# Routed expert rows split into two groups of two sequences, the first group's tiles laid into the attention timeline

## The chip, the cores and the metric

One NeuronCore of one Trainium2 chip runs the whole program in one launch. The metric is the device time in microseconds, shown as the median of several executions. Beside it stands one profiled execution, whose span runs from its first to its last instruction.

## The reference, cut to what matters

Four sequences of 512 tokens, 128 features. A post-norm attention block (a global causal layer, then a layer with a window of 32 keys, 16 query and 4 key heads of 8) is followed by a mixture of 8 experts with 2 chosen per token and a second layer norm. What is computed behind the attention:

```python
x = _layernorm(x + _L0_attn_ref(x, ...), axis=-1)          # 2048 tokens x 128
logits = xf @ router_w.T                                   # 8 experts
topk_p, topk_i = jax.lax.top_k(softmax(logits), 2); topk_p /= topk_p.sum(-1)
for e in range(8):
    mask = (topk_i == e).any(-1)
    mean_w = (topk_p * (topk_i == e)).sum() / max(mask.sum(), 1)   # one number per expert, over ALL tokens
    h = silu(xf @ gate_w[e].T) * (xf @ up_w[e].T)          # 512 wide
    out = out + mask * (h @ down_w[e].T) * mean_w
x = _layernorm(x + out, axis=-1)
```

The weight of an expert is a mean over all 2048 tokens, so it is known only when the last sequence has been routed.

## The kernel before

**Attention by slots.** The work is an order written out by hand. `TIMELINE` (L74) lists groups of four score tiles ("quads"): ten per sequence for the global layer, two for the local one. Each place of `TIMELINE` is two slots; every engine's program runs through the slot numbers in order, and at each slot does the scores or the exponential of that slot and then the steps of the sequences whose tables name it: `FIRST` and `SECOND` (L1436, L1437: projections, rotation, normalising of the first and second layer), `FINISH` (L1439: from the local attention's outputs to the first layer norm, six steps) and `ROUTE` (L1440: router logits and choice, then ranks). In the last third few scores remain: sequence 3's global scores lie in slots 68 to 87, sequence 2's local ones in 88 to 91, sequence 3's local ones in 102 to 105; the slots between have chain steps only.

**Engines.** Each engine executes its own program in order, and waits are on semaphores. TensorE: `score` L570, `value` L607 (two places behind its scores), the small transposes and projections around them. ScalarE: `exponential` L883, `guess_norm` L893 (logarithm and exponential as a first inverse root), copies out of PSUM. VectorE: `rotate` L1049 and `mean_squares`, `scale` L1075, `normalise` L1119, `residual2` L1142 (sum, statistics), `first_result` L1162, `choose` L1181 (the two experts of each token), `take_ranks` L1201, `place` L1207 (row numbers), `add_weights` L1221. Banks of PSUM are handed on by leases (`Lease`, L165).

**Routing.** GpSimd's `scatter` (L487) writes a sequence's tokens by 8 indirect DMAs (L494) to a DRAM tensor of rows sorted by expert. Behind the last sequence VectorE builds the tables (L1307 to L1346): the counts rounded up to 128 rows, the expert and first row of each of 39 tiles (`TILES`, 128 rows each, the most there can be), and the experts' mean weights `mean_w`.

**Experts.** SyncE loads 512 KB of gate and up weights (L419) and the 128 rows of a tile (L422) into four buffers in rotation. TensorE: `turn_rows` L778 (one transpose), `gate_up` L784 (16 products, L791), `down` L794 (8 matmul records, L800). ScalarE: `silu` L973, `copy_rows` L979. VectorE: `hidden` L1349 (silu times up), `weigh` L1359 (result times `mean_w` plus the row), `keep_ids` L1354 (where the rows go). GpSimd: `place_tile` L500 stores the rows by token and choice. The step of tile i is `advance`: gate and up of i+1, turning of i+2, down of i.

**End.** When every tile is stored SyncE loads the rows of the four sequences (L447), VectorE sums the two rows of each token and takes the statistics (`last_sums` L1394, `last_variance`, `last_root`), ScalarE applies the norm (L1008) and SyncE stores (L450). Each row holds the token itself as well, so the sum is twice the wanted value.

## Time and profile before

| | us |
|---|---|
| median of 3 runs | 420.68 |
| lowest, highest | 419.62, 423.94 |
| profiled execution | 420.54 |
| its span | 418.7 |
| TensorE busy | 306.6 |
| VectorE busy | 203.5 |
| ScalarE busy | 180.3 |
| GpSimd busy | 77.3 |

Times in the profile count from the start of the span. PE is TensorE, DVE VectorE, ACT ScalarE, POOL GpSimd, SPq the DMA queue of SyncE. "L791" is a line of the kernel.

### The profile page before, as it was taken

To read this page: it belongs to the slowest core of one execution; us is meant where nothing else is said; L and a number is where in the kernel's file an instruction comes from. 1 tells how busy PE (TensorE), PEld (TensorE's weight loads), DVE (VectorE), ACT (ScalarE), POOL (GpSimd) and SP (SyncE) were. 2 spreads that over 40 slices of the span, in tenths; PEclk is the share of its full clock that TensorE was granted. 3 is DMA by queue.
4 is the path that set the end of the run, shared out by engine and by line. 5 is a ranking of instruction groups with operands and counts; after the bars stand their busy time and mean duration, and the time that the engine had idled before them with its cause. 6 is when DMAs were issued, how large, how long until landed. Compare 5 with 4: busy or idle time off the path is not lost.

```text
span 418.7 us, 9030 instructions
## 1 busy us (share of the span) xinstructions
PE 306.6 (73%) x3015; PEld 218.3 (52%) x3016; DVE 203.5 (49%) x648; ACT 180.3 (43%) x285; POOL 77.3 (18%) x100
## 2 busy tenths in 40 slices
PE   3189988796988869977745862009999999999700
PEld 2144445344444345543434452008999999999700
DVE  1844084825529551495568355812434444434345
ACT  3087876866565654764331420102323332332305
POOL 7000000000000006000420042520323323333300
PEclk9668999998788986998896575558999999999955
DMA  5999991000000001000000000062767666766163
GB/s 152 265 293 221 212 213 31 0 3 2 0 2 2 2 2 54 2 1 2 28 26 0 2 33 21 27 240 80 229 213 251 239 229 227 243 237 225 68 207 101
DMA packets 39598, 45.86 MB, mean 110 GB/s; under 512 B 3472, under 2 KB 32704, under 8 KB 39440
## 3 DMA queue, kind: packets, MB, share of 16 engines
q1 hardware_dynamic: 36640, 38.06, 33.9%
q0 software_dynamic: 2640, 7.29, 5.1%
q8 instruction: 19, 0.31, 0.3%
q10 hardware_dynamic: 288, 0.11, 0.1%
q14 instruction: 11, 0.09, 0.1%
HBM read 30.25 MB, written 15.20 MB: 109 GB/s over the span
## 4 chain that ended last, share of the span: by engine, by line
PE 32%; DVE 8%; issue 5%; DMA 3%; POOL 3%; ACT 2%; SPq 0%; ACTq 0%; DVEq 0%; POOLq 0%
PE ps_s L791 17%; PE ps_w L800 9%; POOL routed_rows L494 3%; PE ps_w L782 1%; PE ps_o L629 1%; DMA routed_rows<-x,slot 1%; DMA v<-expert_rows 1%; ACT x_in L1008 1%; DMA by_cos<-routed_rows 1%; PE ps_s L591 1%; PE ps_w L682 1%; DVE stats L1398 1%; DMA expert_rows<-probs,idu 1%; DVE x_in L1396 1%; PE ps_s L600 0%
## 5 line engine op out<-in xcount | busy, mean ns | idle before, releaser
L887 ACT ACTIVATE probs<-ps_s 128x1024 f32<-128x1024 f32 x96 | 95.6, 1022 | 56.6 <-PE ps_s L586 35.9
L791 PE MATMUL ps_s<-by_sin,staged 128*128 128x128 f32 x624 | 77.2, 278 | 0.0
L791 PEld LDWEIGHTS ps_s<-by_sin,staged 128*128 128x128 f32 x624 | 73.9, 194 | 0.0
L494 POOL DMA_INDIRECT routed_rows<-x,slot x32 | 31.3, 979 | 227.0 <-DVE slot L1219 138.7
L505 POOL DMA_INDIRECT expert_rows<-probs,idu x39 | 37.3, 957 | 85.7 <-DVE idu L1356 71.4
L1352 DVE TENSOR_TENSOR probs<-probs,ps_s 128x512 f32<-128x512 f32 x39 | 26.8, 688 | 52.6 <-PE ps_s L791 52.6
L975 ACT ACTIVATE probs<-ps_s 128x512 f32<-128x512 f32 x39 | 23.3, 597 | 60.5 <-PE ps_s L791 60.5
L621 PE MATMUL ps_o<-probs,v 128*32 128x256 f32 (+3 forms) x512 | 47.2, 477 | 0.0
L800 PE MATMUL ps_w<-mlp_down_sb,probs 128*128 x312 | 41.9, 277 | 1.0 <-DVE probs L1362 0.7
L800 PEld LDWEIGHTS ps_w<-mlp_down_sb,probs 128*128 128x128 f32 x312 | 37.9, 192 | 1.7 <-issue 1.6
L581 PE MATMUL ps_s<-qT,kT 32*128 32x512 f16 (+3 forms) x256 | 34.3, 328 | 4.8 <-ACT probs L887 4.0
L586 PE MATMUL ps_s<-window_sb,half_sb 128*128 128x128 f16 x256 | 30.1, 233 | 0.0
L1056 DVE TENSOR_TENSOR by_cos<-raw,rope_sb 128x640 f32<-128x640 f32 x8 | 6.6, 825 | 40.5 <-ACT raw L855 40.5
L581 PEld LDWEIGHTS ps_s<-qT,kT 32*128 32x128 f16 x256 | 8.6, 94 | 33.4 <-ACT probs L887 17.6
L586 PEld LDWEIGHTS ps_s<-window_sb,half_sb 128*128 128x128 f16 x256 | 15.2, 101 | 20.3 <-issue 20.3
L981 ACT COPY by_sin<-ps_w 128x128 f32<-128x128 f32 x39 | 10.4, 266 | 35.1 <-PE ps_w L807 19.5
L556 PE MATMUL ps_w<-half_sb,qk 128*128 128x128 f16 x128 | 11.0, 245 | 15.2 <-issue 12.5
L1362 DVE SCALAR_TENSOR_TENSOR probs<-ps_w,mean_w,by_cos 128x128 f32<-128x128 f32 x39 | 13.7, 351 | 15.5 <-PE ps_w L800 15.5
L556 PEld LDWEIGHTS ps_w<-half_sb,qk 128*128 128x128 f16 x128 | 9.0, 111 | 16.9 <-issue 13.5
L541 PE MATMUL ps_w<-wqkv,xT 128*128 128x192 f32 x64 | 15.0, 387 | 2.7 <-DMA xT<-in_x_feat 1.9
L629 PE MATMUL ps_o<-probs,v 128*32 128x128 f32 x256 | 11.7, 345 | 6.3 <-DVE o_sb L1117 6.3
L869 ACT COPY qT<-ps_w 128x1024 f16<-128x1024 f16 x8 | 8.1, 1012 | 18.6 <-PE ps_w L556 18.6
(187 smaller groups left out, 384.5 us busy)
## 6 DMA issues: line engine op xcount, KB each, us to landing
...
```

Source lines behind the costliest of these rows:

```text
L494: nc.gpsimd.indirect_dma_start(rows, bass.IndirectOffsetOnAxis(ap=slot[u][:, k, t:t + 1], axis=0), x1[it * HALVES + u][:, t, :], None).the ...
L505: nc.gpsimd.indirect_dma_start(parts, bass.IndirectOffsetOnAxis(ap=idu[n][:, 0:1], axis=0), ys[n], None).then_inc(placed[n], 16)
L556: last = nc.tensor.transpose(bank[:, 256 * c + P * t:256 * c + P * t + P], flat[:, 2 * n + t, P * c:P * c + P], eye16)
L581: nc.tensor.matmul(ps_s[:, n % 2, 512 * h + off:512 * h + off + width], kT[0][u][rows_j, PAD + P * kt:PAD + P * kt + P], qT[0][u][rows_j, ...
L586: last = nc.tensor.matmul(ps_s[:, n % 2, 512 * h + off:512 * h + off + P], eye16, window_sb[:, P:2 * P], start=False, stop=True, skip_grou ...
L621: last = nc.tensor.matmul(ps_o[32 * j:32 * j + HW, bank, P * kt:S], v1[u][:, kt, j, c % 2, :], probs[(2 * q + j // 2) % PN][:, col:col + w ...
L629: last = nc.tensor.matmul(ps_o[32 * j:32 * j + HW, bank, P * piece:P * piece + P], v2[u][:, piece % 2, 2 * k + piece // 2, j, :], probs[(2 ...
L791: last = nc.tensor.matmul(ps_s[:, turn % 2, col:col + P], staged[turn][:, col:col + P], xsT[turn % 2], start=True, stop=True)
L800: last = nc.tensor.matmul(ps_w[:, 1, 0:D], hid[n][:, P * f:P * f + P], mlp_down_sb[:, bass.ds(e * (FC * D) + f * D, D)], start=(f == 0), s ...
L887: nc.scalar.activation(probs[n % PN][:, :], ps_s[:, n % 2, :], ACT.Exp, scale=SCALE).then_inc(exped.sem, 1)
L975: nc.scalar.activation(sg[n], ps_s[:, n, 0:F], ACT.Silu).then_inc(silu_ready, 1)
L1352: nc.vector.tensor_tensor(hid[n], sg[n], ps_s[:, n, F:2 * F], ALU.mult).then_inc(hid_ready, 1)
```

## The change

The expert rows are kept in two groups, sequences 0 and 1, and sequences 2 and 3, each with its own region, tables and at most 23 tiles, 46 in all. Tables of a group are filled on VectorE at slot `ROUTE[b][3]` of its second sequence: 88 and 116. The first group's 23 tiles are placed in slots 93 to 101 and 106 to 119, behind the chain step of the slot on every engine. The second group's follow behind the slots in a loop like the one before.

As `mean_w` isn't known for the first group, its results are copied unweighted by ScalarE (`copy_result`) and stored; later, during the second group's tiles 28 to 31, VectorE sums the two rows of each token with per-token weights (`own_sums`), and adds the token. The first group uses the PSUM banks of the values for turned rows and results, and score banks for gate and up, by leases. The buffers of the tiles move to others (loaded tokens and features), the choices `sel` and `r_s` are kept per sequence. The loads of sequences 0 and 1 for the sums go out on ScalarE's queue behind tile 24. ScalarE loads a function table whenever the next function is of the other set (`need`). `FINISH` and `ROUTE` have new slots, `add_weights` has a slot of its own.

```diff
-CAP = T + P
-PADROW = E * CAP
-TILES = (2 * T + E * (P - 1)) // P
+GROUPS = 2
+CAP = T // GROUPS + P
+PADROW = GROUPS * E * CAP
+TILES = (2 * T // GROUPS + E * (P - 1)) // P
+ALL = GROUPS * TILES
 STAGES = 4
-assert TILES == 39
+assert TILES == 23
...
-            + [(1, 3, k) for k in range(2)] + [None] * 7)
+            + [(1, 3, k) for k in range(2)] + [None] * 9)
 ORDER = [quad for quad in TIMELINE if quad is not None]
+VALUES_AT = {i + (2 if i < 50 else 1): quad for i, quad in enumerate(TIMELINE) if quad is not None}
+TILE_SLOTS = [*range(93, 102), *range(106, 120)]
+SLOTS = 122
+assert len(TILE_SLOTS) == TILES
...
-        flat_cos, flat_sin = (t[:, :, :, :].rearrange("p t h d -> p (t h d)") for t in (by_cos, by_sin))
-        xs = [flat_cos[:, ROW * n:ROW * n + ROW] for n in range(STAGES)]
-        xsT = [flat_sin[:, P * n:P * n + P] for n in range(2)]
+        te_order = sb("te_order", [P, ALL])
+        xs = [xT[0][n // 2][:, ROW * (n % 2):ROW * (n % 2) + ROW] for n in range(STAGES)]
+        xsT = [xT[0][n][:, 2 * ROW:2 * ROW + P] for n in range(2)]
         idu = [sb(f"idu{n}", [P, 1], U32) for n in range(STAGES)]
-        ys = [probs[4][:, P * n:P * n + P] for n in range(STAGES)]
-        sg = [probs[n][:, 0:F] for n in range(2)]
-        hid = [probs[2 + n][:, 0:F] for n in range(2)]
+        ys_sb = sb("ys_sb", [P, STAGES * P])
+        ys = [ys_sb[:, P * n:P * n + P] for n in range(STAGES)]
+        sg = [xT[0][2 + n][:, :] for n in range(2)]
+        hid = [x_in[n][:, :, :].rearrange("p t d -> p (t d)") for n in range(2)]
+        ys_copied = sem("ys_copied")
...
-        fin_z = x_in
+        fin_z = [probs[n][:, 0:S].rearrange("p (t d) -> p t d", d=D) for n in range(2)] + x_in[2:4]
...
+            def free_rows(i):
+                if not isinstance(i, int) or i - STAGES >= TILES:
+                    sp.wait_ge(ys_ready, i - (TILES + STAGES - 1))
+                else:
+                    sp.wait_ge(xs_turned, i - (STAGES - 1))
+                    sp.wait_ge(ids_kept, i - (STAGES - 1))
...
-                sp.wait_ge(ys_ready, i - (STAGES - 1))
+                free_rows(i)
...
-                sp.wait_ge(scattered[u].sem, scattered[u].per * PASSES)
+                sp.wait_ge(scattered[u].sem, scattered[u].at(1, 0))
             for n in range(STAGES):
                 load_tile(row_of(n), n)
-            with sp.Fori(1, TILES // STAGES) as k:
+            for i in range(STAGES, TILES):
+                load_next(i, i % STAGES)
...
+            sp.wait_ge(tables, 4)
+            for i in range(TILES, TILES + STAGES):
+                e = expert_of(i)
+                sp.wait_ge(up_ready, i - (STAGES - 1))
+                load_experts(e, i % STAGES)
+            for u in range(HALVES):
+                sp.wait_ge(scattered[u].sem, scattered[u].at(2, 0))
+            for i in range(TILES, TILES + STAGES):
+                row = row_of(i)
+                free_rows(i)
+                load_tile(row, i % STAGES)
...
-            for b in range(B):
+                sp.wait_ge(placed[n], 16 * ((ALL + STAGES - 1 - n) // STAGES))
+            for b in range(HALVES, B):
...
+                if isinstance(i, int) and i < TILES:
+                    pool.wait_ge(ys_copied, i + 1)
+                else:
+                    pool.wait_ge(ys_ready, i - (TILES - 1))
...
+            for slot_no in range(SLOTS):
+                for b in range(B):
+                    if slot_no == ROUTE[b][1]:
+                        scatter(b // HALVES, b % HALVES)
+                if slot_no in TILE_SLOTS:
+                    i = TILE_SLOTS.index(slot_no)
+                    place_tile(i, i % STAGES)
...
-                pe.wait_ge(exped.sem, exped.at(0, max(n - 1, 0)))
+                ring[n % 2].wait_free(pe)
...
+                ring[n % 2].lend(exped, 0, n + 1)
...
+                if not isinstance(i, int) or i >= TILES:
+                    pe.wait_ge(xsT_ready, i)
+                    bank = ps_w[:, 0, 0:P]
+                else:
+                    o[0].wait_free(pe)
+                    o[0].lend(Event(xsT_ready, 0), 0, i + 1)
+                    bank = ps_o[:, 0, 0:P]
+                nc.tensor.transpose(bank, xs[turn][:, 0:D], eye_sb[:, :]).then_inc(xs_turned, 1)
...
+                if isinstance(i, int) and i < TILES:
+                    ring[i % 2].wait_free(pe)
+                    ring[i % 2].lend(Event(hid_ready, 0), 0, i + 1)
...
+            def first_tile(i, group):
+                if i == TILES * group:
+                    pe.wait_ge(tables, 2 * group + 2)
+                    turn_rows(i, stage(i))
+                    turn_rows(i + 1, stage(i + 1))
+                    gate_up(i, stage(i))
+
+            def tile(i):
+                first_tile(i, 0)
+                if i + 1 < TILES:
+                    gate_up(i + 1, stage(i + 1))
+                if i + 2 < TILES:
+                    turn_rows(i + 2, stage(i + 2))
+                down(i, i % 2)
+
+            for n in range(SLOTS):
+                i, side = divmod(n, 2)
+                quad = TIMELINE[i]
+                if quad is not None:
+                    score(2 * quads_to[quad] - 2 + side)
+                if side == 1 and i in VALUES_AT:
+                    value(quads_to[VALUES_AT[i]] - 1)
+                for work in beside:
+                    work(n)
+                if n == TILE_SLOTS[0]:
+                    pe.wait_ge(loaded["mlp"], 16)
+                if n in TILE_SLOTS:
+                    tile(TILE_SLOTS.index(n))
...
+            def need(which):
+                if held[0] != which:
+                    load_tables(act, which)
+                held[0] = which
...
             def route(b, steps):
...
-                    if n == steps[1]:
+                    if n == steps[2]:
                         weight_ratio(it, u)
...
+            def copy_result(i, n):
+                act.wait_ge(y_ready, i + 1)
+                if i >= STAGES:
+                    act.wait_ge(placed[n], 16 * (i // STAGES))
+                nc.scalar.copy(ys[n], ps_o[:, 1, 0:D]).then_inc(ys_copied, 1)
+
+            def first_tile(i):
+                need(SILU_SET)
+                copy_rows(i, i % 2)
+                copy_rows(i + 1, (i + 1) % 2)
+                silu(i, i % 2)
+
+            def tile(i):
+                if i == 0:
+                    first_tile(0)
+                if i + 1 < TILES:
+                    need(SILU_SET)
+                    silu(i + 1, (i + 1) % 2)
+                if i + 2 < TILES:
+                    copy_rows(i + 2, i % 2)
+                copy_result(i, i % STAGES)
...
+            for i in range(TILES, FIN_LOADS):
+                follow(i, i % 2)
+            for n in range(STAGES):
+                act.wait_ge(placed[n], 16 * ((TILES + STAGES - 1 - n) // STAGES))
+            for b in range(HALVES):
+                act.dma_start(fin_y[b], parts[2 * S * b:2 * S * (b + 1), :].rearrange("(t p k) d -> p t k d", p=P, k=2)).then_inc(fin_loaded[b], 16)
+            for i in range(FIN_LOADS, PLAIN):
...
+            def fill_tables(chain, group):
+
+                own, at = chain, TILES * group
+                count, tiles, starts = c_f[0], c_f[1], c_f[2]
+                base = expert_sb[:, 0:E]
+                own.step(nc.vector.scalar_tensor_tensor(out=count[:, :], in0=run[:, 0, :], scalar=-float(group * E * CAP), in1=base,
+                                                        op0=ALU.add, op1=ALU.subtract))
+                if group == 0:
+                    own.do(nc.vector.tensor_copy(count_1[:, :], count[:, :]))
+                    own.do(nc.vector.tensor_scalar(run[:, 0, :], base, float(E * CAP), None, ALU.add))
...
+            def tile(i):
+                if i == 0:
+                    hidden(0, 0)
+                    keep_ids(0, 0, 1)
+                if i + 1 < TILES:
+                    hidden(i + 1, (i + 1) % 2)
+                    keep_ids(i + 1, (i + 1) % STAGES, (i + 1) // STAGES + 1)
...
+                    if n == steps[2]:
                         add_weights(chain, it, u)
+                    if n == steps[3] and u == HALVES - 1:
+                        fill_tables(chain, it)
...
+            def own_weights(own, b):
+                for k in range(2):
+                    own.do(nc.vector.tensor_tensor(r_t[k][:, :, :], sel[b][k][:, :, :], mean_w[0][:, :].unsqueeze(1).broadcast_to((P, QT, E)), ALU.mult))
+                own.sync()
+                for k in range(2):
+                    own.do(nc.vector.tensor_reduce(own_w[b][:, k, :].rearrange("p (t o) -> p t o", o=1), r_t[k][:, :, :], AX.X, ALU.add))
+                own.sync()
+
+            def own_sums(own, b, tiles):
+                dve.wait_ge(fin_loaded[b], 16)
+                for k in range(2):
+                    for t in tiles:
+                        own.do(nc.vector.scalar_tensor_tensor(out=fin_z[b][:, t, :], in0=fin_y[b][:, t, k, :], scalar=own_w[b][:, k, t:t + 1],
+                                                              in1=(fin_z[b][:, t, :] if k else x1[b][:, t, 0:D]), op0=ALU.mult, op1=ALU.add))
+                    own.sync()
+                for t in tiles:
+                    own.do(nc.vector.bn_stats(stats[:, QT * b + t, :], fin_z[b][:, t, :]))
...
+                if i == FIN_LOADS:
+                    own_weights(own, 0)
+                    own_weights(own, 1)
+                if i >= PLAIN - 2 * HALVES:
+                    piece = i - (PLAIN - 2 * HALVES)
+                    own_sums(own, piece // 2, range(2 * (piece % 2), 2 * (piece % 2) + 2))
...
-            last_sums(0)
-            last_sums(1)
             last_variance(0)
+            last_root(0)
             last_sums(2)
-            last_root(0)
             last_sums(3)
...
-FINISH = {0: (46, 48, 58, 60, 61, 64), 1: (70, 72, 78, 80, 81, 84), 2: (94, 95, 97, 98, 99, 102), 3: (108, 110, 111, 112, 113, 114)}
-ROUTE = {0: (67, 70), 1: (88, 90), 2: (104, 106), 3: (115, 116)}
+FINISH = {0: (46, 48, 58, 60, 61, 64), 1: (69, 71, 75, 78, 80, 81), 2: (93, 95, 96, 97, 98, 102), 3: (105, 107, 108, 109, 110, 112)}
+ROUTE = {0: (67, 70, 70, 70), 1: (83, 85, 88, 88), 2: (103, 105, 105, 105), 3: (113, 115, 120, 116)}
+PLAIN = 32
+FIN_LOADS = 25
```

## Rows read from the trace of the kernel before

**Rows 1.** The page, 40 slices of 10.5 us: TensorE busy, its granted clock.
```profile
PE   3189988796988869977745862009999999999700
...
PEclk9668999998788986998896575558999999999955
```

**Rows 2.** Windows: busy us by engine (PE, PEld, DVE, ACT, POOL), clock, DMA.
```profile
203.70:230.20 26.50, 13.66 (x137) 10.53 (x138) 17.97 (x49) 6.62 (x12) 7.21 (x8) 0.84 0.07 21
230.20:242.40 12.20, 9.40 (x93) 4.78 (x97) 4.39 (x23) 5.19 (x8) 0.00 (x0) 0.50 0.01 2
242.40:267.00 24.60, 10.37 (x103) 8.33 (x103) 13.87 (x74) 4.24 (x8) 9.15 (x10) 0.64 0.08 26
...
289.00:395.10 106.10, 105.13 (x933) 104.33 (x931) 44.40 (x114) 33.23 (x75) 35.42 (x37) 1.00 0.65 218
```

**Rows 3.** Chain that ended last: start, us, what; first and last tile.
```profile
289.07 0.89 PE ps_w L800 x8
289.97 1.79 PE ps_s L791 x16
...
395.12 1.17 PE ps_w L800 x8
```

**Rows 4.** Timeline, ACT, exponential of slot 81: start, us, what.
```profile
178.20 1.04 ACT L887 ACTIVATE probs<-ps_s 128x1024 f32<-128x1024 f32 x1
```

**Rows 5.** Timeline, DVE, 180 to 200: residual, root, copy, logits, end of choice.
```profile
180.82 0.69 DVE L1147 TENSOR_TENSOR z<-ps_w,x_both 128x512 f32<-128x512 f32 x1
...
183.36 0.25 DVE L1045 SCALAR_TENSOR_TENSOR t_a<-inv,ms 128x84 f32<-128x84 f32 x1
...
188.62 0.67 DVE L1117 COPY o_sb<-ps_o 128x512 f32<-128x512 f32 x1
...
196.71 0.19 DVE L1179 COPY lg<-ps_w 128x32 f32<-128x32 f32 x1 [3.90 <-PE ps_w L682]
...
199.67 0.19 DVE L1199 TENSOR_TENSOR sel<-sel 128x32 f16<-128x32 f32 x1
```

**Rows 6.** Timeline, PE: queries' transpose, first local scores of sequences 2 and 3.
```profile
187.18 1.67 PE L556 MATMUL ps_w<-half_sb,qk 128*128 128x128 f16 x16 [2.25 <-issue]
...
193.07 0.59 PE L591 MATMUL ps_s<-half_sb,window_sb 128*128 128x512 f16 x2 [0.72 <-DVE kT L1112]
...
230.16 1.01 PE L591 MATMUL ps_s<-half_sb,window_sb 128*128 128x512 f16 x2 [0.72 <-DVE kT L1112]
```

**Rows 7.** Timeline, DVE: copy of slot 92; first and last step of the tables.
```profile
203.72 0.69 DVE L1117 COPY o_sb<-ps_o 128x512 f32<-128x512 f32 x1
...
266.16 0.16 DVE L1312 TENSOR_TENSOR c_f<-run,expert_sb 128x8 f32<-128x8 f32 x1
...
273.06 0.18 DVE L1341 TENSOR_SCALAR te_order<-c_r 128x39 f32<-128x39 f32 x1
```

**Rows 8.** Chain that ended last: scatter (first, last), row load, first turning.
```profile
265.21 0.97 POOL routed_rows L494
...
274.48 4.22 DMA routed_rows<-x,slot
...
279.52 3.35 DMA by_cos<-routed_rows
...
283.00 0.46 PE ps_w L807
```

**Rows 9.** Timeline, DVE: rotation begins, normalising behind the squares.
```profile
213.96 0.82 DVE L1056 TENSOR_TENSOR by_cos<-raw,rope_sb 128x640 f32<-128x640 f32 x1 [3.00 <-ACT raw L855]
...
218.49 0.36 DVE L1132 RECIPROCAL rden<-ps_w 128x32 f32<-128x32 f32 x1
```

**Rows 10.** Timeline, ACT: table load.
```profile
262.69 1.28 ACT L162 ACT_TABLE_LOAD   x1
```

**Rows 11.** Timeline, DVE: first sum and last variance of the end.
```profile
403.74 0.69 DVE L1396 TENSOR_TENSOR x_in<-v 128x512 f32<-128x512 f32 x1 [6.98 <-DMA v<-expert_rows]
...
411.84 0.64 DVE L1404 BATCH_NORM_AGGREGATE fin_mv<-stats 128x2 f32<-128x6 f32 x8
```

277 lines of the change are left out of this document (135 added, 142 removed).

## The prediction

> **What bounds the kernel now.** I read first the forty slices of the page [rows 1]: TensorE is nearly full up to the middle, thin in slices 18 to 26, where its granted clock too is down to 5 to 7 tenths, and full again in the experts' stage. Then the busy time by stretch [rows 2]: from 203.7 to 267 us TensorE works 13.66 + 9.40 + 10.37 = 33.4 of 63.3 us while the last sequences' chain runs alone; from 289 to 395 it is busy 105.1 of 106.1 us. The chain of waits [rows 3] says the same: per tile 1.79 us gate and up, 0.89 us down, some 0.1 us turning, a period of (395.12 - 289.07)/38 = 2.79 us. So there are two limits in a row: a chain of small steps through three engines, then TensorE. Around both lies what neither fills: 267 to 289 (scatter, tables, loads, first tile) and 395.1 to 418.7 (last sums). The profiled execution took 420.54 us for a span of 418.7: I add 1.8 to spans; the median shown is 420.68, the same within 0.1.
>
> **What the change moves.** 39 tiles become 2 x 23 = 46: seven more, 7 x 2.79 = 19.5 us of TensorE. 23 of them (64.2 us) go between chain steps, where TensorE had 30 us free in 203.7 to 267 and nothing to do up to 283. Were nothing lost, 64.2 us would leave the end, 19.5 are in it already, and much of the rest overfills the gap: the result hangs on the waits. I walk the slots in the order of each engine's program.
>
> **Slots 81 to 91.** The finish of sequence 1 moves three slots forward (its root from 84 to 81, its routing from 88/90 to 83/85). ScalarE ends slot 81's exponential at 179.2 [rows 4] and then waits for the variance, which VectorE makes in 180.82 to 183.3 behind the rotation [rows 5]; so it stands until 183.4, and slot 82's exponential starts at 183.8. VectorE then runs the first result (1.9 us), scale (183.36 to 188.62: 5.3 us), the copy of outputs (0.7): 191.7. Only then the choice (196.71 to 199.9: 3.1 us), which TensorE awaits in slot 85 with its ranks: 194.9 to 195.3. Its queries' transpose of slot 86, before at 187.18, comes at 196.5, and from there to slot 88's scores it took 5.9 us, of which 0.6 was a wait for the moved work [rows 6]: some 5.3 now, 201.8 in place of 193.07, 8.7 late. Slots 88 to 91 took until 202.8, just before the copy of slot 92 [rows 7]; their TensorE work (four scores of 1.0 to 1.6 us, two value products) is 7.5 us and the waits for routing among them are gone: 209.3. **+6.5 us.**
>
> **The tables and the first tile.** In slot 88 VectorE has the weights (ratio at 204.1, 1.4 us) and the whole table fill (266.16 to 273.24, 7.1 us [rows 7]), which stood alone before; its seven passes over 312 columns shrink to 184, some 0.9 less, two copies more: 6.2 us. The copy of sequence 3's outputs (slot 92) is queued behind both and starts at 211.7 instead of 203.72. The scatter is no limit: slots at 196.9, 0.8 to the first issue, 9.3 to the eighth [rows 8], landed by 209.5. The tables stood at 273.14, the first row load left at 279.52, behind four expert loads and a short wait for the scatter, and landed 3.35 us later [rows 8]: some 9 us in all without that wait, 211.5 + 9 = 220.5. TensorE has done slot 92 and the turning of slot 93 by 215.6 and waits 4.9 us, the chain behind it. Then the start-up: from first turning to first down product 283.00 to 289.07, 6.1 us with its waits [rows 3, 8], and the down product 0.9: tile 0 ends at 227.5. Bounds: 3.6 us at the full clock, 6.1 as the row has it; TensorE stood before it in both, so I take the row.
>
> **Slots 94 to 101.** Eight tiles 22.3 us. The chain's TensorE work is the 13.66 of [rows 2] less 2.8 done before tile 0, less 1.5 for the half clock it partly had: 9.4. Waits: the down product of tile i needs the hidden product that VectorE makes at tile i-1's place. In slot 96 rotation and squares (213.96 to 218.45, 4.5 us) and the normalising (1.65 us) lie ahead of it [rows 9]: TensorE waits 2.7. In slot 98 scale 5.3 and residual with variance 2.5 lie ahead, and ScalarE's root comes behind a table load (1.28 us [rows 10]): two tiles hide some 5.5 of about 10.3, wait 4.8. Sum 39.2: 266.7. Bounds 31.7 (none shows) and 46 (each wait twice).
>
> **Slots 102 to 105** are the 12.2 us of 230.2 to 242.4, at 0.50 of the clock throughout [rows 2]; coming from dense tiles I take 1.5 off: 277.4.
>
> **Slots 106 to 119.** Fourteen down products and turnings but thirteen gate and up parts: 14 x 2.79 - 1.8 = 37.3. Chain on TensorE: 10.37 at a mean clock of 0.64, at full clock about 6.2. Waits: first result before its turning 1.1, table fill of the second group 2, small ones 1: 4. So TensorE is through at 324.9. GpSimd's queue matters more: the scatter of sequence 3 stands in slot 115 ahead of tile 18's store. Nine tiles (25.1), the chain's 6.2 and 1.8 of the waits bring the ranks to 310.5; slots and issue 2.2, eight scatters 10.1, the store 0.2 and 2.4 to land: 325.4. The last keep-ids and the last copy of results wait for that buffer; ScalarE's ratio, and so the weights, for the copy: table load 1.28, ratio 0.2, weights 1.4, sum 0.3, product of ones 0.6: 329.2. Then 6.1 to the first down product of group two: 335.3.
>
> **Group two and the end.** 22 x 2.79 = 61.4: 396.7; the finished sequences' sums (two plain passes and statistics per piece, some 2.2 us beside VectorE's 1.3 us per tile of 2.79) pile up for four tiles, mostly inside a slack of 2 us: +0.3. The end before: 395.12 to 418.7, 23.6 us. From the first sum (403.74) to the last variance (411.84) went 8.1 us [rows 11]; with two sequences it is two sums, 3.3 us, so 4.8 leave, and 0.9 I take for two loads in place of four (between 0 and 1.9, half of their 3.8 us). So 17.9: span 414.9, time 416.7, rounded **417**: 0.9% under the median.
>
> **ScalarE's switches.** The new program has eight more table switches; the row shows 1.28 us for one [rows 10], with no instruction behind it for 19 us, so its full price isn't in the trace. Five of them stand where others wait (slots 98, 102, 112, 120 and the first tile of group two). If a switch held the engine as long again, 5 x 1.28 = 6.4 us more: span 421.3, **423**. The Trainium skill, ScalarE: Activation LUTs, What ACT_TABLE_LOAD costs, states that a drain of about 1.38 us comes with each load and that functions should be batched by set; by it an estimate would be 6.9 more. No run here shows it yet.
>
> **The rivals.**
> - *The waits are hidden.* If VectorE's long passes fall beside gate and up parts and the chain's own matmuls run at full clock, then 7.5, 4 and 2.5 us go: **403**. For it: TensorE's queue always holds a tile. Against: one in-order engine has both the chain pass and the hidden product, in that order.
> - *The clock stays low between steps* (the other side). The stretch 203.7 to 230.2 had 0.84 and the next 0.50 [rows 2], after waits of 5 us; the new order keeps waits of 4.9, 4.8 and 5 us. The same two products of a local score took 0.59 us at 193.07 and 1.01 at 230.16 [rows 6], 1.7 times, so a tile would take about 4.8 in place of 2.79, +2.0. At 6.5 such tiles **430**; from 3.7 tiles on the kernel is slower by over 1%. Against: dense tiles ran at 1.00 throughout.
> - *The switches cost double*: 423. For it speaks no row, against it none.
> - *The change doesn't do what it says*: rows come so late that the tiles stand behind the chain, not in it. Then 19.5 are added and 5.7 saved: **434**.
>
> **How the numbers follow.** Forecast 0.40 (412 to 422), waits hidden 0.25, clock 0.22, switches 0.08, no overlap 0.05. A measurement tells about 1% from no change, that is 416.5 and 424.9. Faster: 0.25 and 0.17 of the forecast's, 0.42; same: 0.23 and the switches, 0.31; slower: 0.27. The range 403 to 430 reaches both rivals.
>
> **What would show it.** Steps right: ScalarE idle some 4 us after slot 81's exponential; the copy of slot 92 near 212; first turned tile near 220; TensorE waiting for VectorE's hidden product about 3 and 5 us around slots 97 and 99; the second group's first down product near 335; 18 us from the last down product to the end. Wrong: a granted clock under 0.9 between 227 and 325; that second start before 325 or after 345; table loads longer than 1.3 us in what waits behind them.

## The result, and the profile after

The changed kernel took 438.77 us (median of 4 runs), the kernel before on the same chip 422.22: ratio **1.0365, 95% interval 1.0305 to 1.0425**. Timed again later on another chip it gave 1.0374 (1.0310 to 1.0439). It is 3.7% slower; the prediction was 417.0, 0.9% faster, with a range to 430. Both the side and the range were missed. The measured time is also above the 434 that the rival without any overlap gave. The profiled execution took 439.83 us, its span is 438.0.

The slices of the page after, to be held against [rows 1]:

```profile
PE   3289988886987869769559768699897489999920
PEclk9985899999998989957759998789998698999975
```

The gap of slices 18 to 26 is gone: TensorE is busy 5 to 9 tenths there, and the clock's long dip to 5 to 7 tenths has become many short ones, which reach on into the tiles (slices 26, 31, 33). The stretches, as in [rows 2] (us from and to, length, then busy us of PE, PEld, DVE, ACT, POOL, granted clock, DMA share and GB/s), cut at the copy of slot 92, the first down product, slot 102, the last tile of group one, the first and the last down product of group two:

```profile
184.00:203.70 19.70, 13.60 (x93) 7.48 (x93) 13.06 (x57) 8.37 (x12) 3.45 (x4) 0.57 0.04 12
203.70:231.70 28.00, 17.14 (x183) 12.39 (x184) 10.05 (x44) 8.05 (x12) 4.23 (x5) 0.70 0.33 111
231.70:273.60 41.90, 33.24 (x303) 31.77 (x302) 23.06 (x62) 17.01 (x37) 7.67 (x8) 0.96 0.39 131
273.60:339.30 65.70, 56.85 (x524) 51.56 (x521) 31.87 (x136) 27.34 (x57) 28.35 (x30) 0.87 0.47 145
339.30:351.70 12.40, 6.88 (x40) 6.50 (x39) 3.47 (x17) 4.76 (x8) 1.38 (x2) 0.72 0.30 100
351.70:419.70 68.00, 63.85 (x541) 62.26 (x540) 33.20 (x98) 19.41 (x43) 20.47 (x22) 0.97 0.60 200
```

The waits that the prediction named are in the timeline, at their places. ScalarE behind slot 81, then the table fill's last step and the copy of slot 92 behind it, then TensorE's waits in slot 92, at the first tile, in slots 97, 99 and 103 and at the switch of groups; the number in brackets is the idle time just before, with what ended it:

```profile
185.24 0.20 ACT L972 ACTIVATE ln_s<-ln_s 128x4 f32<-128x4 f32 x1 [4.17 <-DVE ln_s L1267]
```

```profile
213.83 0.17 DVE L1380 TENSOR_SCALAR te_order<-c_r 128x23 f32<-128x23 f32 x1
214.03 0.69 DVE L1224 COPY o_sb<-ps_o 128x512 f32<-128x512 f32 x1
```

```profile
214.78 1.97 PE L685 MATMUL ps_w<-eye_sb,o_sb 128*128 128x128 f32 x8 [5.04 <-DVE o_sb L1224]
224.59 0.45 PE L810 MATMUL ps_o<-eye_sb,xT 128*128 128x128 f32 x1 [4.93 <-DMA xT<-routed_rows]
249.54 0.66 PE L696 MATMUL ps_w<-eye_sb,on 128*128 128x128 f32 x4 [2.79 <-DVE on L1241]
264.15 1.60 PE L837 MATMUL ps_o<-mlp_down_sb,x_in 128*128 x8 [4.70 <-DVE x_in L1386]
278.57 1.11 PE L712 MATMUL ps_w<-eye_sb,x 128*128 128x128 f32 x4 [3.18 <-DVE x L1278]
332.22 1.42 PE L837 MATMUL ps_o<-mlp_down_sb,x_in 128*128 x8 [2.16 <-DVE x_in L1386]
344.49 0.60 PE L875 MATMUL ps_w<-c_f,ones_sb 128*128 128x8 f32 x2 [5.07 <-DVE c_f L1482]
```

The waits of 2.7 and 4.8 us forecast around slots 97 and 99 came out at 2.79 and 4.70. The second ended as forecast, with VectorE's hidden product (L1386). The first ended with the normalised outputs (L1241), a step of the chain: its size was right, and what it waited for was not. Two of the three signs of being wrong came too: the granted clock from 227 to 325 us was 0.89, and group two's first down product came at 351.65. What was forecast too short stands between the waits:

| step of the walk | forecast us | after | missed by |
|---|---|---|---|
| start to the exponential of slot 81 (same in [rows 4]) | 178.2 | 180.05 | 1.9 |
| to the scores of slot 88 | 23.6 | 24.1 | 0.5 |
| to the copy of slot 92 | 9.9 | 9.9 | 0 |
| to the first turned tile | 8.8 | 10.6 | 1.8 |
| to the first down product | 6.1 | 7.1 | 1.0 |
| to the scores of slot 102 | 40.1 | 41.9 | 1.8 |
| slots 102 to 105 | 10.7 | 13.6 | 2.9 |
| slots 106 to 119 | 47.5 | 52.1 | 4.6 |
| to the first down product of group two | 10.4 | 12.3 | 1.9 |
| 22 tiles | 61.7 | 67.2 | 5.5 |
| tail | 17.9 | 19.2 | 1.3 |

The misses add up to 23.1, the 438.0 us measured less the 414.9 forecast, but for rounding. No single step explains them; nearly every one was forecast too short.

In group two the place is plain. The dense period is 2.79 us still (354.44 to 357.23), then a tile's rows come late, and the next gate and up part takes 3.58 us for 1.95:

```profile
354.44 1.06 PE L837 MATMUL ps_w<-mlp_down_sb,x_in 128*128 x8
...
357.23 1.06 PE L837 MATMUL ps_w<-mlp_down_sb,x_in 128*128 x8
358.12 1.95 PE L822 MATMUL ps_s<-xT,staged 128*128 128x128 f32 x16
361.80 0.33 PE L810 MATMUL ps_w<-eye_sb,xT 128*128 128x128 f32 x1 [1.73 <-DMA xT<-routed_rows]
362.65 1.15 PE L837 MATMUL ps_w<-mlp_down_sb,x_in 128*128 x8 [0.52 <-issue]
363.64 3.58 PE L822 MATMUL ps_s<-xT,staged 128*128 128x128 f32 x16
```

ScalarE had issued the two loads of 512 KB for the sums of sequences 0 and 1 at 354.78. In the windows around them the DMA engines are full:

```profile
352.00:356.00 4.00, 4.00 (x38) 4.00 (x37) 2.02 (x6) 0.98 (x3) 0.96 (x1) 1.00 0.26 87
356.00:360.00 4.00, 4.00 (x37) 3.88 (x35) 2.18 (x11) 1.46 (x3) 1.31 (x2) 1.00 0.94 320
358.00:362.00 4.00, 2.27 (x20) 2.02 (x18) 2.33 (x12) 0.60 (x1) 0.96 (x1) 1.00 1.04 384
```

**Reading executions against each other.** Up to slot 68 every kernel here runs the same work, yet the exponential of slot 68 began at some 147 to 158 us and that of slot 80 at 172.2 to 184.7, from one trace to the next. Behind it the traces repeat well: from that exponential to the end the first trace of the changed kernel shows 259.2 us and its second 259.1 (single stages inside it differ by up to 3 us). Below, "behind slot 80" is that stretch; the kernel before has 241.9 (418.7 less 176.8), from the one trace that there is of it. The times tell less: the changed program gave ratios of 1.0365, 1.0374 and 1.0303 in three comparisons (the third is the run below that meant to load each set twice), so that 0.7% between runs of different comparisons says nothing. Two of the traces below (tables in slot 102, and the same set loaded twice) are of executions over 1.5% longer than the fastest of their kernel, and only distances behind slot 80 are read from them.

### The profile page after: what moved, and what is told of

The parts are those of the page before. It is cut to its first block, busy times and chain, and to the rows that moved or that the text cites. A ratio compares the mean times of both kernels' runs of the same rounds, so it can differ in the third digit from the quotient of the medians.

```text
span 438.0 us, 9361 instructions
## 1 busy us (share of the span) xinstructions
PE 337.0 (77%) x3190; PEld 248.0 (57%) x3191; DVE 212.9 (49%) x699; ACT 202.7 (46%) x330; POOL 83.6 (19%) x107
## 4 chain that ended last, share of the span: by engine, by line
PE 33%; DVE 10%; DMA 5%; ACT 3%; issue 3%; SPq 1%; ACTq 0%; DVEq 0%; POOLq 0%
PE ps_s L822 17%; PE ps_w L837 5%; PE ps_o L837 4%; DMA xT<-routed_rows 2%; DMA expert_rows<-ys_sb,idu 2%; DMA v<-expert_rows 1%; ACT L167 1%; PE ps_o L667 1%; PE ps_w L593 1%; PE ps_w L810 1%; PE ps_w L720 1%; PE ps_o L810 1%; PE ps_s L628 1%; DVE sq L1360 1%; DVE x_in L1386 0%
## 5 line engine op out<-in xcount | busy, mean ns | idle before, releaser
L822 PE MATMUL ps_s<-xT,staged 128*128 128x128 f32 x736 | 99.3, 294 | 0.6 <-ACT xT L1052 0.6
L822 PEld LDWEIGHTS ps_s<-xT,staged 128*128 128x128 f32 x736 | 94.9, 209 | 1.2 <-ACT xT L1052 0.8
L535 POOL DMA_INDIRECT expert_rows<-ys_sb,idu x46 | 44.1, 959 | 135.3 <-ACT ys_sb L1058 62.9
L1386 DVE TENSOR_TENSOR x_in<-xT,ps_s 128x512 f32<-128x512 f32 x46 | 31.5, 686 | 62.6 <-PE ps_s L822 60.8
L1047 ACT ACTIVATE xT<-ps_s 128x512 f32<-128x512 f32 x46 | 27.5, 598 | 59.5 <-PE ps_s L822 59.4
L837 PE MATMUL ps_o<-mlp_down_sb,x_in 128*128 x184 | 26.0, 287 | 7.4 <-DVE x_in L1386 6.9
L623 PE MATMUL ps_s<-window_sb,half_sb 128*128 128x128 f16 x256 | 30.9, 239 | 0.0
L837 PEld LDWEIGHTS ps_o<-mlp_down_sb,x_in 128*128 128x128 f32 x184 | 23.7, 201 | 8.1 <-issue 8.1
L837 PE MATMUL ps_w<-mlp_down_sb,x_in 128*128 x184 | 24.9, 278 | 2.4 <-issue 0.8
L837 PEld LDWEIGHTS ps_w<-mlp_down_sb,x_in 128*128 128x128 f32 x184 | 22.4, 192 | 3.5 <-issue 3.4
L593 PE MATMUL ps_w<-half_sb,qk 128*128 128x128 f16 x128 | 11.9, 260 | 11.5 <-issue 10.3
L1058 ACT COPY ys_sb<-ps_o 128x128 f32<-128x128 f32 x23 | 6.2, 268 | 25.2 <-PE ps_o L837 22.4
L593 PEld LDWEIGHTS ps_w<-half_sb,qk 128*128 128x128 f16 x128 | 10.4, 120 | 12.8 <-issue 10.9
L667 PE MATMUL ps_o<-probs,v 128*32 128x128 f32 x256 | 11.2, 330 | 6.9 <-DVE o_sb L1224 6.0
## 6 DMA issues: line engine op xcount, KB each, us to landing
routed_rows<-pad_rows SPq DMA_DIRECT2D x8, 1206.0 KB, 20.4
mlp_down_sb<-in_down_t POOLq DMA_DIRECT2D x1, 2048.0 KB, 14.3
x_in<-in_x_tok SPq DMA_DIRECT2D x4, 256.0 KB, 4.5
xT<-in_x_feat SPq DMA_DIRECT2D x4, 256.0 KB, 6.0
```

The source lines that it names most:

```text
L535: nc.gpsimd.indirect_dma_start(parts, bass.IndirectOffsetOnAxis(ap=idu[n][:, 0:1], axis=0), ys[n], None).then_inc(placed[n], 16)
L593: last = nc.tensor.transpose(bank[:, 256 * c + P * t:256 * c + P * t + P], flat[:, 2 * n + t, P * c:P * c + P], eye16)
L623: last = nc.tensor.matmul(ps_s[:, n % 2, 512 * h + off:512 * h + off + P], eye16, window_sb[:, P:2 * P], start=False, stop=True, skip_grou ...
L667: last = nc.tensor.matmul(ps_o[32 * j:32 * j + HW, bank, P * piece:P * piece + P], v2[u][:, piece % 2, 2 * k + piece // 2, j, :], probs[(2 ...
L822: last = nc.tensor.matmul(ps_s[:, turn % 2, col:col + P], staged[turn][:, col:col + P], xsT[turn % 2], start=True, stop=True)
L837: last = nc.tensor.matmul(bank, hid[n][:, P * f:P * f + P], mlp_down_sb[:, bass.ds(e * (FC * D) + f * D, D)], start=(f == 0), stop=(f == F ...
```

## The experiments

**One part undone at a time.** The finish and routing of sequence 1 in the slots of the kernel before, with the first group's tables moved from slot 88 to 90:

```diff
-FINISH = {... 1: (69, 71, 75, 78, 80, 81), ...
-ROUTE = {... 1: (83, 85, 88, 88), ...
+FINISH = {... 1: (70, 72, 78, 80, 81, 84), ...
+ROUTE = {... 1: (88, 90, 90, 90), ...
```

> The changed kernel with the finish and the routing of sequence 1 back in the slots of the kernel before (70 to 84, 88 and 90) and the first group's tables in slot 90. Theory (each small term of the walk was sized too low, the wait that the moved finish makes is one of them): ScalarE's 4.2 us of waiting after slot 81 goes, the copy of slot 92 comes at about 210 instead of 214.0 us, the first turned tile at about 219 instead of 224.6; 434 us, 1.1% under the changed kernel. Rival (the seven extra tiles and the clock are the whole loss): the chain takes the time back later, 438 to 439 us.

435.41 us, ratio to the kernel before 1.0239 (1.0166 to 1.0313); 256.0 us behind slot 80, 3.2 less. The copy of slot 92 came at 209.7 and the first turned tile at 220.0. Part of that is the earlier start of this execution (slot 80 at 176.3, changed 178.8); counted from slot 80 they are 2.0 and 2.1 us earlier than in the changed kernel's first trace and 0.9 and 0.5 than in its second. So the moved finish costs something, but most of the gain did not come where the theory put it: the table fill still stands ahead of the copy.

All tiles of group one in slots 106 to 128:

```diff
-TILE_SLOTS = [*range(93, 102), *range(106, 120)]
+TILE_SLOTS = list(range(106, 129))
```

> The changed kernel with the first group's 23 tiles in slots 106 to 128, one after the other, in place of 93 to 101 and 106 to 119; nothing else moved. Theory (in slots 93 to 101 a tile fills little of the chain's gaps, since engines take their work in order, while the switch to group two stands open for 12.3 us at the end): slots 92 to 105 take 39 us as before the change, slot 106 begins near 253 us, the 23 tiles and the chain's rest take 78, the tables, the weights and the scatter of group two lie under tiles, so that its first down product comes 3 us behind the last tile's, near 334 instead of 351.7; 420 us, 4% under the changed kernel, about the kernel before. Rival 1 (padding alone is the loss; tiles do the same good in any slot): 438, the same. Rival 2 (the fewer tiles in the chain, the less is hidden, as the change intends): 9 tiles leave the gaps of slots 93 to 101, 12 to 16 us are added, 452.

434.57 us, ratio 1.0230 (1.0176 to 1.0284), 254.5 behind slot 80. Rival 2, on which the change rests, fell: taking nine tiles out of the gap made the kernel 4.7 us shorter, not 12 longer. My 420 was too low. I had left out the first tile's start-up (turned at 256.9, first down product 264.1), and group two's first down product came 7.3 us behind the last tile's, not 3.

The same with the old finish, tables in slot 102, weights in slot 118:

> The kernel with the tiles in slots 106 to 128, and besides the finish and routing of sequence 1 in the old slots, the first group's tables in slot 102 (behind the chain's long steps) and the second group's weights in slot 118. Theory: the copy of slot 92 comes at 204 us as in the kernel before, slot 106 begins at 243 to 245, the first turned tile is not late, for the tables are 10 us earlier than slot 106; 410 to 413 us, 2 to 3% under the kernel before, 1.5 to 2% under the one with the late tiles alone. Rival (padding): seven tiles more than before cost 19.5 us, the gap of 16 us before the first tile is saved and nothing else: 424 or more.

433.16 us, ratio 1.0111 (1.0060 to 1.0163), 254.6 behind slot 80. The theory's 410 to 413 was missed by over 20 us; the rival's 424 or more holds. The copy of slot 92 is back at the old distance (27.0 us behind slot 80; before 26.9). With the old finish and the tables in slot 90 it was 33.3, so the fill ahead of it accounts for 6.3 us, about its own length (6.2). But first turning came 50.1 us behind that copy. I put that down to slot 102's tables, which now stand on the path of slots 102 to 105.

The loads of the sums in four pieces, one for each of four tiles:

```diff
-            for b in range(HALVES):
-                act.dma_start(fin_y[b], parts[...]...).then_inc(fin_loaded[b], 16)
             for i in range(FIN_LOADS, PLAIN):
+                if i - FIN_LOADS < 2 * HALVES:
+                    b, first = (i - FIN_LOADS) // 2, 2 * ((i - FIN_LOADS) % 2)
+                    act.dma_start(fin_y[b][:, first:first + 2], lines[:, first:first + 2]).then_inc(...)
                 follow(i, i % 2)
```

> The changed kernel with the two loads of 512 KB each for the sums of sequences 0 and 1 cut into four of 256 KB, one ahead of each of four tiles. Theory (the two loads take all the DMA engines for some 3 us, a tile's rows come late, TensorE waits 1.7 us and the next tiles run at the half clock, 4 us in all): 435 us, 0.9% under the changed kernel, and no wait of TensorE for rows near 361. Rival (the lost time there is the clock's own or the sums' on VectorE): 438 to 439, the same.

435.31 us, ratio 1.0228 (1.0151 to 1.0305), 255.9 behind slot 80. From the first to the last down product of group two it is 64.9 us, and 64.0 to 65.5 in the other traces with 23 tiles a group and split loads; the traces with whole loads have 66.6 to 70.3 for the same tiles. The same two tiles now, with the rows in time and no half clock behind them:

```profile
356.40 1.15 PE L838 MATMUL ps_w<-mlp_down_sb,x_in 128*128 x8
357.39 1.95 PE L823 MATMUL ps_s<-xT,staged 128*128 128x128 f32 x16
359.38 0.33 PE L811 MATMUL ps_w<-eye_sb,xT 128*128 128x128 f32 x1
360.23 1.15 PE L838 MATMUL ps_w<-mlp_down_sb,x_in 128*128 x8 [0.52 <-DVE x_in L1389]
361.22 1.95 PE L823 MATMUL ps_s<-xT,staged 128*128 128x128 f32 x16
```

**No overlap at all.** Group one's 23 tiles behind the chain, in slots 122 to 144:

> The changed kernel with all 23 tiles of the first group behind the chain, in slots 122 to 144: nothing of them is laid between chain steps. Theory (the gap between chain steps is latency, which queued tiles stretch about as much as they fill it): the chain ends near 278 us, 23 tiles and the start-up take 70, group two follows with no switch to wait for; 436 to 442 us, within 1% of the changed kernel. Rival (the tiles laid in the gap are hidden, as the change means them to be, and only padding and clock spoil it): some 30 us of TensorE's free time is no longer used, 460 us or more.

445.34 us, ratio 1.0470 (1.0405 to 1.0534), 263.5 behind slot 80: 4.3 us longer than changed, near the 436 to 442 of the theory and far from the rival's 460. In the same comparison the changed program took 438.69, 6.7 less. So the whole overlap is worth some 4 to 7 us. This run with the changed one prices it stage by stage (windows: without tiles from the copy of slot 92 to the exponential of slot 102, from there to the first turned tile, from there to the last down product; then the first of these stretches with nine tiles in it):

```profile
218.80:250.60 31.80, 17.49 (x155) 12.77 (x156) 17.98 (x49) 6.57 (x13) 0.00 (x0) 0.66 0.23 76
250.60:281.90 31.30, 17.68 (x172) 11.82 (x171) 15.07 (x76) 8.24 (x16) 7.69 (x8) 0.61 0.05 18
281.90:353.60 71.70, 68.05 (x573) 67.37 (x569) 26.91 (x91) 26.75 (x69) 28.03 (x29) 0.93 0.67 209
...
214.00:275.30 61.30, 46.49 (x415) 42.57 (x415) 26.19 (x69) 22.61 (x46) 8.16 (x9) 0.84 0.41 137
```

Nine tiles stretch the first from 31.7 to 61.3 us: they cost 29.6 us (30.9 by the second trace, 62.6 us). TensorE stands idle 14.3 us in it without tiles and 14.8 with them, so its idle time did not shrink. The 29.6 are more than the 9 x 2.79 = 25.1 us that nine tiles take in the dense stage, but they also hold the wait of 4.93 us for the first tile's rows and its start-up, 7.1 us from first turning to first down product (9.9 where the tiles stand behind the chain). Without that wait, and with the start-up counted as one period, 20.4 are left: some 4 to 5 us of the nine tiles are hidden, and the wait for the rows spends them again.

From slot 102's exponential to the end of the steps it is 31.4 without tiles and 62.9 with fourteen (to the last down product), which would take 39.1 alone: 7.6 us are hidden there (10.7 by the second trace, 59.8 us). In all, 23 tiles with their start-up take 71.7 us behind the chain and add 29.6 + 31.5 = 61.1 laid into it: 10.6 us are hidden. Of these the switch to group two takes 4.5 back: from the last down product of group one to the first of group two it is 8.9 us without overlap and 13.4 with it, where TensorE waits 5.07 us ahead of the product of the weights.

**The price of padding.** The first eight tiles of group two are computed a second time at the end:

```diff
+AGAIN = 8
-ALL = GROUPS * TILES
+ALL = GROUPS * TILES + AGAIN
```

> The changed kernel with eight tiles more at its end: the first eight of group two are computed and stored a second time (the same values to the same rows). It prices a tile of padding in the last stage. Theory (TensorE bounds it: 2.79 us a tile before, and 0.26 more where loads and the clock disturb it): +22.3 to +24.4 us, 461 to 463 us, so that the seven tiles of the change cost 19.5 to 21.4. Rival (the end is bound by transfers or by VectorE's sums, which a tile more doesn't touch): under +15 us, 454 or less.

460.48 us, ratio 1.0833 (1.0767 to 1.0899), just under the 461 to 463 expected; 280.2 behind slot 80, 21.0 more, 2.6 us a tile (2.7 by the times, beside 438.69 for the changed program in the same comparison). Then 20 tiles a group; the three left out of each hold no token with these inputs, while 23 is what the worst routing needs:

```diff
-TILES = (2 * T // GROUPS + E * (P - 1)) // P
+TILES = 20
-TILE_SLOTS = [*range(93, 102), *range(106, 120)]
+TILE_SLOTS = [*range(93, 102), *range(106, 117)]
```

> The changed kernel with 20 tiles a group in place of 23 (slots 93 to 101 and 106 to 116, then 20 in group two): the three left out of each group hold no token with these inputs. Theory (padding is a term of its own, as dear among chain steps as at the end, 2.5 to 2.8 us each): 15 to 17 us less than the changed kernel beside it, ratio to the kernel before 0.995 to 1.003: 40 tiles in two groups then take what 39 took in one, and the laying of 20 of them into the chain is worth nothing net. Rival 1 (padding in the first group is hidden in the chain's gaps): 8 us less, 1.015 to 1.02. Rival 2 (the waits and the clock are the loss, not the padding): the same as the changed kernel.

429.27 us, ratio 1.0126 (1.0015 to 1.0237), beside 1.0374 of the changed kernel in the same comparison. 248.3 behind slot 80, 10.9 us less for six tiles, between the theory's 15 to 17 and the 8 of rival 1. The timeline around its switch of groups shows where the rest stays: eight scatters (L523), the tile stores (L534) behind them, the weights, the row loads, and TensorE idle 6.17 and 8.63 us.

```profile
323.57 0.96 POOL L523 DMA_INDIRECT routed_rows<-x,slot  x1 [0.30 <-issue]
...
331.98 0.60 PE L874 MATMUL ps_w<-c_f,ones_sb 128*128 128x8 f32 x2 [6.17 <-DVE c_f L1481]
332.52 0.95 POOL L523 DMA_INDIRECT routed_rows<-x,slot  x1 [0.30 <-issue]
333.78 0.96 POOL L534 DMA_INDIRECT expert_rows<-ys_sb,idu  x1 [0.30 <-issue]
...
339.31 4.09 SPq L429 DMA_DIRECT2D xT<-routed_rows  x4
341.20 0.45 PE L809 MATMUL ps_w<-eye_sb,xT 128*128 128x128 f32 x1 [8.63 <-issue]
```

The last tile of group one ends 13 us earlier, its last down product 146.6 us behind slot 80 in place of 159.5; group two's first turning comes only 3.0 earlier, 163.2 in place of 166.2 (the second trace of the changed kernel has 156.6 and 164.9). With the tiles spread among its steps the chain of sequence 3, its scatter in GpSimd's queue and its weights set the start of group two, not TensorE. The three tiles fewer in group two gave the other 8 us.

**The parts together.** Late tiles, old finish, tables in slot 100 (`ROUTE[1] = (88, 90, 90, 100)`), routing of sequence 2 in slots 106 and 108, split loads:

> The tiles in slots 106 to 128 with the old finish of sequence 1, and now the first group's tables in slot 100 (behind the copy of heads, where the chain waits for exponentials), the routing of sequence 2 in slots 106 and 108 (under tiles), the second group's weights in slot 120 again, and the split loads. Theory (the walk's terms add: with the tables in slot 102 the chain from the copy of slot 92 to the first turned tile took 50.1 us, where 38.7 plus some 4 of waiting are there without them): first turned tile 43 to 45 us behind the copy of slot 92, 2 us less behind the loads; ratio to the kernel before 0.99 to 1.00. Rival (padding alone: seven tiles cost 19.5 us, the gap gives 16 back, the rest is fixed): 1.01, as with the tables in slot 102.

429.31 us, ratio 1.0162 (1.0086 to 1.0238), 251.9 behind slot 80; first turning 45.0 us behind the copy of slot 92. The theory's 0.99 to 1.00 was missed; the rival's 1.01 is nearer. It is 7.3 us less than changed, while late tiles, old finish and split loads alone gave 4.7, 3.2 and 3.3, 11.2 together: the gains add up in part only. First turning, counted from slot 80, moved from 77.1 us with the tables in slot 102 to 74.2. The kernel stays slower than the one before. With 20 tiles a group:

> The best placement so far (tiles from slot 106 on, old finish of sequence 1, tables in slot 100, routing of sequence 2 under tiles, split loads) with 20 tiles a group, slots 106 to 125. Theory: 1.016 less 15 to 17 us, ratio to the kernel before 0.975 to 0.985, so that the change's idea pays some 2% once its padding is gone. Rival (the placement's gain and the padding's are the same idle time, and don't add): 0.995 or more.

**414.91 us, ratio 0.9804 (0.9730 to 0.9879)**: faster than both kernels, 236.1 behind slot 80, and 15.8 less than with 23 tiles, 2.6 each. It holds only where no group needs more than 20 tiles. The kernel before kept its 39 tiles, the most that any routing needs, in this comparison. What it would gain by leaving out its own empty tiles was not measured, so the 2% are not shown to come from the overlap.

**ScalarE's switches.**

> The changed kernel with each of ScalarE's nine table switches in the slots and ahead of the tiles loading its set twice. Theory (a switch holds the engine for its 1.28 us and no more, and four or five of them stand where TensorE or the chain waits): +4 to +7 us, 443 to 446 us. Rival 1 (a switch also holds the engine a second time as long, as the rival of the prediction had it): +10 to +13 us, 449 to 452. Rival 2 (all switches are hidden by the tiles on TensorE): 438 to 440, the same.

438.69 us, ratio 1.0303 (1.0232 to 1.0373), 258.4 behind slot 80. Its trace has the same eleven table loads as the changed kernel: the second load of the same set was not in the program that ran. So it tells nothing of switches; it is a third run of the changed kernel. Loads that alternate between the two sets do all run:

```diff
                 if held[0] != which:
-                    load_tables(act, which)
+                    for each in (which, held[0], which):
+                        load_tables(act, each)
```

> The changed kernel with two table loads more at each of ScalarE's nine switches (the set wanted, the other, the set wanted again; 1.28 us each by the trace, 23.1 us of ScalarE in all). Theory (a load holds the engine for 1.28 us and no more; four switches stand where TensorE or the chain waits: at 254, 256, 276 and 341 us of the trace; the rest lie under tiles): the stretch from slot 80's exponential to the end grows from 259.1 to 267 to 271 us, 447 to 451 us in all. Rival 1 (each load also drains the engine as long again, 18 loads more): 20 us or more, over 459. Rival 2 (all switches lie under tiles): under 2 us more, 440 or less; then the prediction's 6.4 us for them was worth nothing.

453.74 us, ratio 1.0702 (1.0639 to 1.0766); 273.5 behind slot 80, 14.4 more than the changed kernel's 259.1. Its trace has 29 table loads. Three in a row take 3.86 us, and the function stands right behind:

```profile
252.03 3.86 ACT L167 ACT_TABLE_LOAD   x3
255.90 0.27 ACT L938 ACTIVATE inv<-ms 128x84 f32<-128x84 f32 x1
```

So no drain of the load's length comes with each load: 0.01 us lie between. But 14.4 of the 23.1 us loaded in addition reached the end, more than the 8 to 12 of my theory and less than the 20 of rival 1; most of it, 8.7 us against the first trace of the changed kernel and 11.9 against the second, between slot 102's exponential and the last tile of group one.

**The half clock.** In the changed kernel a stretch at 1.2 GHz begins at or just behind each of six waits of 3.2 to 5.1 us (the 3.58 us of one gate and up part above is such a stretch too, behind a wait of 1.73, and so is one of 3.35 us behind the wait of 2.16 at 332.22). Idle products ahead of them, into a bank that the next step overwrites:

```diff
+            def fill(bank, count):
+                for _ in range(count):
+                    nc.tensor.matmul(bank, eye_sb[:, :], eye_sb[:, :], start=True, stop=True)
```

> The changed kernel with idle products (identity by identity into a bank that the next step overwrites) ahead of TensorE's six longest waits: 14 before the turning of slot 83, 16 in slot 92, 16 before the first tile, 14 before the seventh tile's down product, 10 before the turning of slot 103, 16 before group two; 0.22 us each at the full clock, so that each fits into its wait of 3.2 to 5.1 us. Theory (each such wait is followed by 3 to 17 us at the half clock, and that is some 8 of the lost us): the granted clock stays at 1.00 through the slots behind them, 431 to 434 us, 1 to 2% under the changed kernel. Rival (the clock's loss lies in TensorE's waiting time and costs nothing): 438 to 441.

438.94 us, ratio 1.0307 (1.0229 to 1.0385), as the rival had it and as the changed program in the same comparison (438.69). The last 16 were misplaced: they stood behind the wait for the weights and took 6.3 us by themselves.

> The changed kernel with the idle products of the run before, those of group two now ahead of the wait for the weights, where TensorE stands 5 us, instead of behind it, where they took 6.3 us by themselves. Theory (the lost clock costs some 8 us more than in the kernel before; idle products in the waits keep it granted; the other five fillers brought the exponential of slot 102 3.7 us forward, counted from that of slot 80): the second group's first down product 5 to 6 us earlier than with the misplaced filler, ratio to the kernel before 1.015 to 1.022. Rival (lost clock costs nothing, the engine waits anyway): 1.03 to 1.036, as changed.

436.0 us, ratio 1.0337 (1.0258 to 1.0415), in the rival's range, so nothing that the times can tell. In its trace the clock is back (first tile and slots to 102, windows of TensorE alone: busy us, granted clock, DMA):

```profile
202.00:226.00 24.00, 19.17 (x202) 0.93 0.40 125
226.00:268.00 42.00, 36.49 (x367) 1.00 0.44 135
```

and it has 253.8 us behind slot 80, 5.4 less than changed. Group two's first down product came 164.6 us behind slot 80, 7.1 earlier than with the misplaced filler, where 5 to 6 were expected, and 6.3 to 8.3 earlier than in the two changed traces. Some of that was lost again among group two's tiles (70.1 us; 67.2 and 69.0 in the changed traces), where one wait for rows took 3.55 us. So the trace speaks for a cost of the half clock and the times don't show it; its other executions ran longer, 435 to 438 us at a mean clock of 0.92 to the profiled one's 431 at 0.90. Among these a higher mean clock did not make an execution shorter.

> The kernel before, nothing of the change, with idle products ahead of its waits: 18 in slot 94, 16 and 10 before the turning and the ranks of the last sequence, 10 before the product of the weights, 60 in the gap ahead of the first tile. It asks what the half clock from 228 to 245 and from 252 to 286 us costs the chain. Theory (TensorE's steps of the chain are on the path and take half as long at the full clock): 8 us of the 14 lost there, the experts start at 275 us, ratio 0.98. Rival (the chain is bound by VectorE and latencies): 0.995 to 1.00.

427.16 us, ratio 1.0102 (1.0053 to 1.0151). The first 18 stood ahead of a step of sequence 3 that waited only 0.4 us, and pushed it back by 3.1, so that neither theory nor rival was tested. The same mistake is in this one:

> The first kernel of this call (late tiles, tables in slot 100, split loads) with idle products ahead of two waits: 18 before the turning of slot 94 (TensorE stands 5.6 us there) and 20 before the first tile (6.5 us). Theory: slots 94 to 110 at the full clock, 3 to 5 us less than without them, ratio to the kernel before 0.98 to 0.99. Rival: the same as without them, within 0.3%.

433.77 us, ratio 1.0236 (1.0145 to 1.0326). At the right steps:

> The kernel before with idle products ahead of its waits as in the earlier run, but the first 18 at the step that stands 5.6 us (the turning of sequence 2's second layer, at 220 us) in place of a step of sequence 3 that doesn't wait. Theory (steps of the chain at the half clock are on the path): no half-clock stretch between 225 and 245, the exponential of slot 92 2 us or more earlier than the 55.0 us behind that of slot 80, ratio 0.985 to 0.99. Rival (the chip grants the same share of full clock however it is asked, or the chain doesn't hang on TensorE): 0.997 to 1.01.

> The placement with late tiles, tables in slot 100 and split loads, with idle products ahead of its two long waits: 18 before the turning of sequence 2's second layer (5.6 us) and 20 before the first tile (5.4 us). Theory (the half clock that followed, from 215 to 253 us in its trace, costs 2 to 4 us): the stretch from slot 80's exponential to the end falls from 251.9 to 248 to 250 us, ratio to the kernel before 1.007 to 1.011. Rival (as in the kernel before, idle products gain nothing that the times show): 1.013 to 1.02.

The kernel before so filled took 424.6 us, ratio 1.0027 (0.9969 to 1.0085), slot 102's exponential 55.1 us behind slot 80 as without them (the expectation calls it slot 92's): the rival holds. The experts' first down product came 111.2 us behind slot 80 (112.1 without them), but from there to the last of the 39 it took 109.4 us for 106.2, at a granted clock of 1.00 in both. With one trace of each this stays unexplained. The late placement so filled took 428.6 us, ratio 1.0106 (1.0055 to 1.0156) beside 1.0162 (1.0086 to 1.0238) unfilled, and 251.3 us behind slot 80 beside 251.9, which the theory put at 248 to 250. The ratio is in the theory's range and the stretch isn't, so the two are not told apart.

## Why the prediction was wrong

**What held.** The order of events, the wait of slot 99 (4.70 us for 4.8), the size of slot 97's (2.79 for 2.7, by luck, since it waited for another step), ScalarE's 4.17 us behind slot 81, the table fill's 6.2 us, the row load's delay of 4.93 at the first tile, the scatter ahead of the last stores in GpSimd's queue. The direction failed, since the gains and costs nearly cancel and I sized the costs 20 us too low. Four terms of the sum were too small: the loads put at nothing beside group two's tiles, the seven switches that I left without a price, the full clock that I took behind every wait, and the switch between the groups.

**The dense tiles of group two** (61.4 + 0.3, measured 67.2) were the largest miss. The term for the two loads of 512 KB was zero; they and the half clock behind them cost some 4 us, and cutting them up gave back 3.3 of the trace, 2.3 of it between these tiles. Three later stretches lose some 2 us beyond the period, where I had 0.3 for the sums on VectorE; I did not take them apart, and that the sums cause them is not shown.

**Slots 102 to 119** (10.7 + 47.5, measured 65.7). I gave two of ScalarE's nine switches a price and let tiles hide the rest. The trace with 18 loads more shows 0.80 us on the path for each 1.28 loaded. By that share the nine switches would cost 9 x 0.80 = 7.2 us, an estimate from above: a first load may still fit into a wait that the second and third overfill. In slots 102 to 105 I had also taken 1.5 us off for the full clock. The trace shows the half clock there: turning and router product took 1.11 and 1.88 us, as before the change (1.13 and 1.88). How the rest of the 7.5 us divides stays open. The rival "switches cost double" gave them 6.4 us for a reason that is wrong. The Trainium skill, ScalarE: Activation LUTs, What ACT_TABLE_LOAD costs, puts a drain of some 1.38 us beside each load; the function behind three loads began 0.01 us after them, so the measurement decides against it here. The advice of the same page, Table sets: the hidden batching unit, to batch calls by set agrees with the 14 us that 18 more loads cost.

**The clock.** My forecast took tiles at 2.79 us behind every wait. The trace has a half-clock stretch behind each of six waits, and in slots 102 to 119 (granted clock 0.87 over the stretch) three gate and up parts of 2.70, 2.89 and 3.35 us in place of 1.95. I held this as a rival (430) and set it apart from the forecast, where it was a part of it. How much it costs stays open: the trace with idle products is 5.4 us shorter, while the four comparisons of times (the first two runs with idle products and the two at the right steps) lie between 0.6% shorter and 0.3% longer. The rival's own price of 13 us is not borne out. Its limit of 3.7 slow tiles for 1% was a slip as well: 424.9 less 416.7 at 2.0 us a tile makes 4.1.

**The switch between the groups** (10.4, measured 12.3) and the first tile (8.8 and 6.1, measured 10.6 and 7.1) were forecast short in the same way. The runs do not take these three apart.

**What the overlap is worth.** I wrote that 64.2 us of tiles would leave the end. They did, and came back: the kernel without any overlap is only 4.3 us longer by the trace and 6.7 by the times. The rival that priced it at 434 was 11 us too low, so the forecast was short even where nothing overlaps. Nine tiles in slots 93 to 101 stretched the chain by 29.6 us, start-up included. I had the stage nearly right (39.2 us for eight tiles and the chain's work), and did not draw the conclusion, that such a sum contains little overlap. Before, slots 92 to 102 took 28.1 us (55.0 less 26.9) with TensorE busy 13.66 of 26.5 us [rows 2]; a tile ahead of a step that is ready delays the chain, by up to its own length.

**Padding** was sized right for the last stage (2.79; measured 2.6), and is the largest part of the loss: seven tiles cost 18.4 us at that price, and the changed trace is 17.3 us longer behind slot 80 than the one before. In the changed placement some 5 of the 8 us of group one's three empty tiles are masked, because the chain and the scatter of sequence 3 set the start of group two. The best placement of 23 tiles removes 7.3 us and stays 1.6% behind the kernel before; with 20 tiles it is 2.0% ahead. That is shown for these inputs alone, and against a kernel before that keeps all of its own padding.

**The first 180 us** differ by some 9 us between traces of the changed kernel's own work up to slot 80 (175.3 to 184.7), so that 1.9 us of the miss say nothing.
